# Delta-rule layer in two halves: gates of all tokens first, roots on ScalarE

## The diff under test

The gates of all tokens are projected ahead of everything else into one bank, and their chain on VectorE runs once for all tokens. Projections, Gram products and picks run in two halves; the projections of the second half stand beside the first inverse. Squares are taken by ScalarE from PSUM into one buffer, VectorE sums them, ScalarE takes the square root for four tiles at a time, VectorE clamps it and takes the reciprocal, and GpSimd scales keys and queries. The decays of the first half are turned before the second Gram products, those of the second half in the middle of the products with the inverse.

```diff
                 # GpSimd
-                for t in range(NT):
-                    pool.wait_ge(ss_ok, t + 1)
-                    pool.tensor_tensor(rnorm[:, t, :], ssum[:, t, :], minus_half[:, 0:1].broadcast_to([P, 2 * NH]), ALU.pow).then_inc(nrm_ok, 1)
+                def unit_length(t):
+
+                    pool.wait_ge(rn_ok, t // 4 + 1)
+                    for w in range(2):
+                        kq = kq_tok[:, w, t, :].rearrange("p (h d) -> p h d", d=DH)
+                        ins = pool.tensor_tensor(kq, kq, rnorm[:, t, w * NH:(w + 1) * NH].unsqueeze(2).broadcast_to([P, NH, DH]), ALU.mult)
+                    ins.then_inc(kq_ok, 1)
...
+                for t in range(NT // 2):
+                    unit_length(t)
+                scale_queries(0)
+                for t in range(NT // 2, NT):
+                    unit_length(t)
+                scale_keys(0)
+                scale_queries(1)
+                scale_keys(1)
                 # ScalarE
+                act.wait_ge(dve_ab, 1)
+                act.activation(a_exp, a_exp, ACT.Exp)
+                act.activation(u, z, ACT.Abs).then_inc(act_ab, 1)
...
+                def project_rows(t):
+
                     act.wait_ge(c_mm, t + 1)
                     s0 = 4 * (t % 2)
+                    if t:
+                        act.wait_ge(ss_ok, t)
+                    act.activation(sq, ps[:, s0, :], ACT.Square).then_inc(sq_ok, 1)
                     act.copy(kq_tok[:, :, t, :], ps[:, s0, :].rearrange("p (w n) -> p w n", w=2))
-                    act.copy(ab[:, t, :], ps[:, s0 + 2, 0:2 * NH])
                     act.copy(v_tok[:, t, :], ps[:, s0 + 1, 0:D])
                     act.activation(gate[:, t, :], ps[:, s0 + 1, D:2 * D], ACT.Silu).then_inc(c_out, 1)
...
+                def lengths(g):
+
+                    act.wait_ge(ss_ok, 4 * g + 4)
+                    act.activation(rnorm[:, 4 * g:4 * g + 4], ssum[:, 4 * g:4 * g + 4], ACT.Sqrt).then_inc(nrm_ok, 1)
...
+                for t in range(NT // 2):
+                    project_rows(t)
+                    if t == 3:
+                        act.wait_ge(dve_ab, 2)
+                        act.activation(alpha, alpha, ACT.Exp, scale=-1.0).then_inc(alpha_ok, 1)
+                    if t == 4:
+                        lengths(0)
+                lengths(1)
...
+                gram_parts(0)
+                for t in range(NT // 2, NT):
+                    project_rows(t)
+                    if t == 12:
+                        lengths(2)
+                lengths(3)
+                for n in range(4):
+                    decay_rows_back(n, 2 + n % 2)
+                gram_parts(1)
                 # TensorE
                 for t in range(NT):
-                    if t == 12:
-                        gate_rows(0)
+                    for c in range(FC):
+                        mm = pe.matmul(ps[:, 3, 2 * NH * t:2 * NH * t + 2 * NH], xnt4[:, c, t * P:(t + 1) * P], w_cat[:, c, 4 * D:],
+                                       start=(c == 0), stop=(c == FC - 1))
+                mm.then_inc(ga_mm, 1)
...
+                pe.wait_ge(gd_ok, 1)
+                gram(0)
+                turn_products(0)
+                for t in range(NT // 2, NT):
+                    project(t)
+                pe.wait_ge(gu_out, 4)
+                turn_decays(0, (2, 3))
+                pe.wait_ge(dt_out, 4)
+                gram(1)
                 turn_products(1)
...
                     if t == NT // 2:
                         pe.wait_ge(wq_act, t - 1)
+                        turn_decays(1, (4, 5))
+                        pe.wait_ge(dt_out, 8)
                         turn_inverse(1)
                 # VectorE
+                def square_sums(t):
+
+                    dve.wait_ge(sq_ok, t + 1)
+                    dve.tensor_reduce(ssum[:, t, :], sq.rearrange("p (h d) -> p h d", d=DH), AX.X, ALU.add).then_inc(ss_ok, 1)
+
+                def inverse_lengths(g):
+
+                    tiles = slice(4 * g, 4 * g + 4)
+                    dve.wait_ge(nrm_ok, g + 1)
+                    step(dve.tensor_scalar(ssum[:, tiles], rnorm[:, tiles], 1e-12, None, ALU.max))
+                    step(dve.reciprocal(rnorm[:, tiles], ssum[:, tiles]))
+                    dve.tensor_scalar(rnorm[:, tiles, NH:], rnorm[:, tiles, NH:], DH ** -0.5, None, ALU.mult).then_inc(rn_ok, 1)
...
+                gate_sums()
+                gate_betas()
+                square_sums(0)
+                gate_series()
+                square_sums(1)
+                gate_alphas()
+                for t in range(2, 8):
+                    square_sums(t)
+                    if t == 4:
+                        inverse_lengths(0)
+                    if t == 5:
+                        gate_units()
+                        decay_rows(1, 5)
+                    if t == 6:
+                        decay_rows(5, DH)
+                        gate_products()
+                inverse_lengths(1)
+                decayed_betas(0)
...
-                dve.wait_ge(c_mm, NT)
-                decayed_betas(0)
-                pick(0)
-                gate_chain(1)
-                for t in range(1, 8):
+                for t in range(NT // 2):
                     pick(t)
...
                 row_products(0)
+                sums_after = {5: 8, 7: 9, 9: 10, 10: 11, 11: 12, 12: 13, 13: 14, 14: 15}
                 for i in range(1, DH):
                     inverse_row(0, i)
-                    if i % 2 and i < DH:
-                        pick(8 + i // 2)
+                    if i in sums_after:
+                        square_sums(sums_after[i])
+                    if i == 12:
+                        inverse_lengths(2)
+                inverse_lengths(3)
                 dve.wait_ge(gd_ok, 1)
+                dve.wait_ge(c_mm, NT)
                 decayed_keys(0)
-                decayed_betas(1)
+                for t in range(NT // 2, NT):
+                    pick(t)
+                    if t == 8:
+                        decayed_betas(1)
                 for n in (1, 3):
                     take_inverse(dve, n)
                 row_products(1)
```

More of the change, by code:

```diff
@@ L143, in build @@
         gp, _ = view(7 * R, [NT, NH, 2, DH])
-        a_u, _ = view(4 * R + R // 2, [DH, 8, DH])
+        a_us = [view(v + R // 2, [DH, 8, DH])[0] for v in (3 * R, 4 * R)]
         gk, _ = view(4 * R, [NT * NH, DH])
@@ L150, in build @@
         decay, _ = view(6 * R, [2, DH, 8, DH])
[L151 to L156, removed]
+        t_prod = [view(v, [R // 2])[0] for v in (8 * R + R // 2, 6 * R)]
+        sq, at = view(8 * R, [2 * D])
+        k_f, kq_one, pick_act = [], [], []
+        for v in (at, 5 * R):
+            for dst, shape in ((k_f, [2, 2, P]), (kq_one, [2, 2, 2, 2, P]), (pick_act, [2, 4, 8, DH])):
+                part, v = view(v, shape)
+                dst.append(part)
+            assert v in (9 * R, 6 * R - 2 * D), v
+        o_sq, _ = view(4 * R, [D])
         t_blk, _ = view(5 * R, [NT * NH, 2, DH])
@@ L336, in build @@
         pp_ok = sem("pp_ok")
+        rn_ok = sem("rn_ok")
+        sq_ok = sem("sq_ok")
+        ga_mm = sem("ga_mm")
         pm_ok = sem("pm_ok")
@@ L798, in scale_heads, with scale_queries, scale_keys @@
                     return pool.tensor_tensor(kq, kq, gd[:, 1 - w, rows_of(half)].unsqueeze(2).broadcast_to([P, P, DH]), ALU.mult)
-                for half in range(2):
+                def scale_queries(half):
                     pool.wait_ge(gt_mm, NT // 2 * (half + 1))
-                    pool.wait_ge(gd_ok, half + 1)
+                    pool.wait_ge(gd_ok, 1)
                     scale_heads(1, half).then_inc(qg_ok, 1)
+                def scale_keys(half):
                     pool.wait_ge(gk_ok, half + 1)
                     scale_heads(0, half).then_inc(kd_ok, 1)
+                for t in range(NT // 2):
[6 more added lines that the diff above has]
+                scale_keys(1)
                 pool.wait_ge(g_out, 2 * NT)
@@ L958, in _ @@
                 act.wait_ge(d_w3, 96)
[L960 to L977, removed]
+                act.wait_ge(dve_ab, 1)
+                act.activation(a_exp, a_exp, ACT.Exp)
+                act.activation(u, z, ACT.Abs).then_inc(act_ab, 1)
+                act.wait_ge(act_ab, 1)
+                act.activation(u, u, ACT.Exp, scale=-1.0)
@@ L997, in _ @@
[L997 to L1019, removed]
@@ L1020, in _, with gram_parts @@
-                for n in range(8):
+                def lengths(g):
+                    act.wait_ge(ss_ok, 4 * g + 4)
+                    act.activation(rnorm[:, 4 * g:4 * g + 4], ssum[:, 4 * g:4 * g + 4], ACT.Sqrt).then_inc(nrm_ok, 1)
+                def gram_parts(half):
+                    k_, kq_, odd_ = k_f[half], kq_one[half], pick_act[half]
+                    lo = NT // 2 * half
+                    for t in range(lo, lo + NT // 2 + 1):
+                        if t < lo + NT // 2:
+                            act.wait_ge(gt_mm, t + 1)
```

(184 more changed lines are left out.)

78 lines of the change are left out of this document (8 added, 70 removed).

## The computation

```python
q = (x @ Wq).reshape(b, s, H, D); k = (x @ Wk)...; v = (x @ Wv)...
q = _l2norm(q) / math.sqrt(D)          # t / max(sqrt(sum t*t), 1e-12)
k = _l2norm(k)
dt = jax.nn.softplus(x @ Walpha + dt_bias)
alpha = jnp.exp(-jnp.exp(A_log) * dt)
beta = jax.nn.sigmoid(x @ Wbeta)
def step(state, inp):
    q_t, k_t, v_t, a_t, b_t = inp
    state = a_t[..., None, None] * state
    stored = jnp.einsum('bhij,bhj->bhi', state, k_t)
    delta = b_t[..., None] * (v_t - stored)
    state = state + jnp.einsum('bhi,bhj->bhij', delta, k_t)
    o_t = jnp.einsum('bhij,bhj->bhi', state, q_t)
    return (state, o_t)
out = out * jax.lax.rsqrt(var + 1e-06) * rms_w
return out * jax.nn.silu(x @ Wgate) @ Wout
```

## The kernel as it stood

| what | value |
|---|---|
| time, median of 3 runs | 1444.86 us (1443.35 to 1450.76) |
| the profiled execution: its own time, its span | 1442.1 us, 1440.3 us |
| first projection starts (PE L1335) | 624.38 us |
| last row of the first inverse ends (DVE L1816) | 806.2 us |
| first row of the second inverse starts (DVE L1814) | 826.57 us |
| granted TensorE clock, 638 to 729 us | 0.82 |
| granted TensorE clock, 729 to 780 us | 0.53 |
| granted TensorE clock, 780 to 800 us | 0.50 |
| a table load of ScalarE | 1.28 us |

### Profiler output for the unedited kernel

One profiled execution on the slowest core, in us unless ns is written; L12 is line 12 of the kernel. 1 busy time (PEld: TensorE's weight loads), 2 busy tenths in 40 slices (PEclk: granted clock), 3 DMA queues, 4 the chain that ended last, 5 costly groups with the idle time before them and its releaser, 6 DMA issues.

```text
span 1440.3 us, 34034 instructions
## 1 busy us (share of the span) xinstructions
PE 1166.7 (81%) x14742; PEld 735.5 (51%) x14742; DVE 775.8 (54%) x1673; ACT 528.9 (37%) x938; POOL 370.3 (26%) x408
## 2 busy tenths in 40 slices
PE   7888999898899999997666547666778089999991
PEld 5653223222222256653344436555567089999991
DVE  4367997898899022244678792666348212122122
ACT  2315777676677822223354222322113011111110
POOL 3224001855503041049910200442002400000004
PEclk9999999999999999999755665555558589999996
DMA  8954003002000140000000000000000499888853
GB/s 312 229 155 146 27 22 71 16 30 62 20 29 30 33 135 1 0 1 0 0 2 2 2 3 4 5 5 4 5 5 4 146 367 330 294 305 312 296 190 120
DMA packets 73921, 133.96 MB, mean 93 GB/s; under 512 B 9420, under 2 KB 50956, under 8 KB 67884
## 3 DMA queue, kind: packets, MB, share of 16 engines
q1 hardware_dynamic: 71484, 124.58, 26.3%
q0 software_dynamic: 2288, 7.21, 1.5%
HBM read 107.59 MB, written 24.12 MB: 91 GB/s over the span
## 4 chain that ended last, share of the span: by engine, by line
PE 61%; DVE 14%; POOL 11%; issue 7%; ACT 3%; DMA 3%; SPq 0%; POOLq 0%; DVEq 0%; ACTq 0%
PE ps L1568 12%; PE ps L1223 7%; PE ps L1236 6%; PE ps L1579 6%; POOL arena L793 5%; PE ps L1164 5%; PE ps L1286 4%; PE ps L1297 4%; DVE arena L1814 3%; PE ps L1176 3%; PE ps L1498 2%; PE ps L1477 2%; DVE arena L1816 2%; DVE arena L1621 2%; PE ps L1465 1%
## 5 line engine op out<-in xcount | busy, mean ns | idle before, releaser
L1621 DVE TENSOR_REDUCE arena<-ps 128x1 f32<-128x512 f32 x512 | 327.1, 685 | 56.6 <-PE ps L1164 54.3
L912 ACT ACTIVATE arena<-ps 128x1024 f32<-128x1024 f32 x256 | 247.9, 1022 | 74.0 <-PE ps L1223 73.8
L1568 PE MATMUL ps<-arena 128*128 128x128 f32 x1472 | 171.0, 277 | 3.0 <-issue 2.5
L1568 PEld LDWEIGHTS ps<-arena 128*128 128x128 f32 x1472 | 170.6, 194 | 4.9 <-issue 2.9
L1236 PE MATMUL ps<-arena 128*32 128x512 f32 x1024 | 138.0, 611 | 0.6 <-ACT arena L912 0.6
L1223 PE MATMUL ps<-arena 98*128 98x512 bf16 (+1 forms) x512 | 136.8, 388 | 0.8 <-ACT arena L912 0.5
L1995 DVE TENSOR_TENSOR arena<-ps,arena 128x256 f32<-128x256 f32 x92 | 39.1, 425 | 166.9 <-ACT arena L1091 166.9
L1164 PE MATMUL ps<-arena 64*128 64x512 bf16 (+2 forms) x512 | 117.3, 392 | 9.0 <-DMA arena<-q_rest 5.2
L1091 ACT ACTIVATE arena<-ps 128x256 f32<-128x256 f32 x92 | 35.3, 384 | 209.3 <-PE ps L1568 209.3
L1164 PEld LDWEIGHTS ps<-arena 64*128 64x128 bf16 (+2 forms) x512 | 28.9, 93 | 159.6 <-DVE arena L1621 131.9
L674 POOL TENSOR_TENSOR rstd<-var_eps,minus_half 128x1 f32<-128x1 f32 x64 | 38.5, 602 | 245.3 <-DVE var_eps L1607 245.3
(11 more groups left out here) (232 smaller groups left out, 1688.4 us busy)
## 6 DMA issues: line engine op xcount, KB each, us to landing
arena<-in_ew SPq DMA_DIRECT2D x23, 2048.0 KB, 7.9
arena<-in_ew SPq DMA_DIRECT2D x23, 1024.0 KB, 11.1
arena<-in_x_t SPq DMA_DIRECT2D x4, 2048.0 KB, 14.4
q_main<-arena SPq DMA_DIRECT2D x8, 512.0 KB, 6.1
arena<-q_main SPq DMA_DIRECT2D x8, 512.0 KB, 6.9
av_dram<-arena SPq DMA_DIRECT2D x16, 256.0 KB, 2.0
xs_dram<-arena POOLq DMA_DIRECT2D x1, 2944.0 KB, 13.2
ys_dram<-arena SPq DMA_DIRECT2D x23, 128.0 KB, 10.4
```

The lines of the kernel that those rows point to most:

```text
L912: act.activation(prob[:, n % 2, 2 * g:2 * g + 2, :], ps[:, 2 * g:2 * g + 2, :], ACT.Exp, scale=DH ** -0.5).then_inc(exp_out, 1)
L1568: mm = pe.matmul(ps[:, m, (2 * half + i) * ET:(2 * half + i + 1) * ET], ew1[:, slot, c, col:col + P], xst[:, t % 2, c, :], start=(c == 0), ...
L1621: dve.tensor_reduce(mxq[:, m % 2, half, qt, c:c + 1], ps[:, bank, :], AX.X, ALU.max).then_inc(max_out, 1)
```

## Forecast, written ahead of the run

GpSimd's sixteen powers, 86.3 us, were taken to set the pace. Six terms (48, 26, 7, 43, 24, 14 us) gave 162 us instead of 202; with 6 us taken back, the forecast was 1411 us, 1399 to 1426.

## Timing with the edit

Run time went down by 2.6%.

The changed kernel takes 1408.69 us (median of 4 runs, 1406.04 to 1411.62) against 1444.90 us (1443.35 to 1450.76): a ratio of 0.9743, 95% interval 0.9709 to 0.9777, or 36.2 us less. Its profiled execution took 1409.67 us with a span of 1407.9 us.

A forecast was written before the change was run, and what follows sets the result against it.

The forecast's parts named there:

- one step: Before the change, between projections and Gram products: Gram products can't start before the last lengths; GpSimd's powers take 86.3 us.
- The new path: First projection to second inverse in the changed kernel: 162 us instead of 202, all later work shifting by it.
- eight Gram tiles: First half's Gram products, after the decay rows: 2.9 us per tile, 26 us with the start.
- turning and row products: Between the first Gram tiles and the first inverse: 7 us.
- the first inverse and what stands beside it: First inverse on VectorE, 32 us; with sums, roots and decayed keys beside it, 43 us.
- the second Gram tiles: Second half's Gram products, after the first inverse: 24 us.
- turning up to the second inverse: After the second Gram tiles: turning, products and the inverse's transposes, 14 us.
- The mis-sized term: Start of the new path: gates, eight projections and decay rows, ScalarE and VectorE sharing one buffer of squares, 48 us.
- the 6 us taken back: Deduction from the new path's saving, for a slowed clock in the second projections and GpSimd operations holding VectorE rows.
- one reason: Second projections, beside the first inverse: they start on a slowed clock, 0.53 at 729 to 780 us.
- The other reason: VectorE rows beside GpSimd: 32 added, shorter GpSimd operations may hold them, as one of 3.68 us did before.
- The strongest way to end slower: Second projections at half clock, 28 us more; 32 GpSimd operations holding VectorE, 19 us; both on path: 1451 us; slower 0.03.

## Looking back

### Why the prediction was right, and where a step missed

The prediction of 1411 us (1399 to 1426) came 2.3 us above the measured 1408.7 us. The main cause of the gain is that the layer now runs in two halves, so that the projections of the second half (copies, sums and roots with them) stand beside the first inverse on VectorE, a stage of 43.6 us. With this overlap alone undone the kernel took 1427.6 us, 18.9 us more, of which 2.7 us are one row of VectorE that took longer beside GpSimd there. The second cause is that ScalarE's roots replaced GpSimd's powers: with the powers put back it took 1420.9 us, 12.2 us more, or 10.2 us when both are set against the kernel before as it ran beside them. If the two add up, some 5 to 7 of the 36.2 us are left for the rest: the gates done once and first, the second picks taken out of the first inverse, the decays turned earlier. None of these was run by itself, and the medians of the kernel before alone lay between 1444.3 and 1446.9 us, so how they share it stays open.

- That GpSimd's sixteen powers, 86.3 us, set the pace is right for VectorE, but one step was misread: Gram products were said to be unable to start before the last lengths. In the kernel before the first Gram tile was turned at 711.0 us, while the last two powers ran on to 721.5 us. Nor do the powers give the size of the gain: roots put into the old order alone brought only 11.7 us, since VectorE's own gates, sums and scalings fill most of the time; its row behind the last scaling came 86.6 us after the first projection instead of 97.9 us. The forecast escaped this by summing the whole new path and not the powers.
- The new path, 162 us from the first projection to the second inverse, took 165.5 us. Five of its six terms held within 3 us: eight Gram tiles 26 us (25.3), turning and row products 7 (6.6), the first inverse and what stands beside it 43 (43.6), the second Gram tiles 24 (21.0), turning up to the second inverse 14 (13.4).
- The mis-sized term is the first: gates, eight projections and decay rows at 48 us took 55.6 us. The narrow gate projections ran at a granted clock of 0.50, 1.2 GHz, for 13.9 us, and the first wide tile still took 6.3 us, where later ones take 3.4 us. Moved behind two wide tiles the same narrow products took 8.1 us, but the kernel became no faster (1413.3 us). The clock is not all of it: the eight projections were done at 671.3 us, and TensorE then waited 7.4 us for VectorE's decay rows and gate products. With one head of sixteen scaled on GpSimd the same term took 53.6 us, and with the powers in place of the roots 52.9 us. How much the clock alone costs stays open, as no run had the gates first at the full clock.
- Of the 6 us taken back, one reason failed: the second projections were to start on a slowed clock. The clock was 0.50 over the Gram tiles ahead of them (682 to 707 us), but 0.99 over the projections (710 to 735 us), and these were done at 739.0 us, beside a first inverse that lasted to 757.2 us, off the path. It was the gate projections that ran at the slow clock. The other reason, that GpSimd's new scalings hold up rows of VectorE, was right and smaller: with GpSimd scaling one head of sixteen, rows of VectorE became about 2.4 us shorter and the stretch 1.5 us.
- That the forecast came so close is in part luck: the first term was 7.6 us short, the other five together 4.1 us long, and the 6 us taken back, for a reason that in part did not occur, covered the 3.5 us left: 168 us against 165.5 us.
- The strongest way to end slower needed the half clock in the second projections and 0.6 us lost to each of 32 operations, 19 us; the clock there was 0.99 and the rows lost about 2.4 us in all.

The Trainium skill, GPSIMD Engine Reference, section Key points, says that GpSimd shares its SBUF interfaces with VectorE, with contention for VectorE instructions in a 2-port mode or with two SBUF inputs. The trace agrees: the four small decay rows with two inputs in SBUF took 2.26 us beside GpSimd and 0.92 us without, while sums of squares, with one input, took 0.68 us either way. Not every such row lost: a late row of the inverse with two inputs (1352 elements) took 2.56 us beside GpSimd and 2.51 us in the kernel before, where GpSimd stood still, while GpSimd's eight scalings beside the late rows took 9.60 us, where its first eight took 6.63 us.

### What to carry to other kernels

When one engine's long operations stand between two stages, removing them is worth only as much as the next engine's work beneath them allows: here, with sixteen operations of 5.4 us gone from the old order, 11.7 us came back. Look for two stages that load different engines and lie one after the other, and cut the data into halves so that the second half of one runs beside the first half of the other; here that was worth some 18 us even with the operations replaced. Price the new path stage by stage, with the clock that the engine has when it gets there.

### What the runs showed of the hardware that was not expected

TensorE came to the gate projections with the short turns of the last tiles behind it, with waits of 0.3 to 0.8 us between. The clock was 1.00 from 618 to 624 us and 0.50 from 625 to 626 us, ahead of the first narrow product. TensorE then ran 64 narrow products of 32 columns without a gap, busy for 13.90 of 14 us, and was granted 0.50 throughout; it rose only under the wide products behind them (0.61 over the next 7 us, then 1.00). Where wide products of 512 columns started in the same place, the clock rose sooner: 0.76 over their first 7 us and 1.00 over the next 7 in the kernel before, 0.60 over the first 7 us and then 1.00 with the narrow products moved behind two wide tiles. In that kernel the narrow products began at 1.00 and the clock fell to 0.50 some 6 us into them, at about 643.8 us, though TensorE had not stopped. So under narrow products the clock did not rise here, and once fell without a gap.

The Trainium skill, TensorE: Matmul & The Clock Gate, Part 1, names two levels, 1.2 and 2.4 GHz, and calls the lower one the default that activity releases. The windows here agree with the levels (0.50 and 1.00). With the release they agree for the wide products alone: 13.90 us of narrow ones left the clock at 0.50.
